# Another job order for each of the five engines of a fused adaLN attention and feed-forward block

### What does this kernel compute?

```python
mod = (_silu(L0_c) @ L0_wmod).reshape(L0_c.shape[0], 6, 1, -1)
sa, ca, ga, sb, cb, gb = (mod[:, 0], mod[:, 1], mod[:, 2], mod[:, 3], mod[:, 4], mod[:, 5])
ga = (2 * (ga >= 0) - 1) * jnp.maximum(jnp.abs(ga), 0.25)      # gb the same way
...
h = _layernorm(x, axis=-1) * (1 + ca) + sa                     # x: 16 x 1024 x 256, f32
x = x + ga * attention(h)      # 16 heads of 16 channels, causal, softmax with the row's maximum, then WO
h = _layernorm(x, axis=-1) * (1 + cb) + sb
x = x + gb * ffn(h)            # 8 groups: (h @ W1.T + b1) @ W2.T + b2, no activation between
```

### What was edited?

Only the five strings change. No instruction is added or dropped: PE's string has the same number of every letter, except that 80 maxima jobs each are now written M and N, where 78 were M and 82 N (the two name the same job with its two head tiles in the order 0, 1 or 1, 0). The letters that matter below: on PE, `M`/`N` scores for the maxima, `E` scores for the exponentials, `V` the products with v_ones, `v` `q` projections, `z` the heads of the last passes picked from the output, `w` the output product (of the last half in two pieces by channels), `c`/`T` transposes of the second norm (`T` for the last half, two tiles each), `f` a piece of the feed forward, `K` one product that nobody reads, issued behind the last copy of the attention output. On DVE, `R` reads the next PSUM bank (a maximum, a residual), `S` the statistics of two tiles of the last half, `C` their normalisation. On POOL, `e` the inverse root for `C`, `Y` the bias added to two tiles.

```diff
--- before.py
+++ after.py
@@ -95,34 +95,34 @@
 EXP_END = [sum(len(exp_slots(i)) for i in range(n + 1)) for n in range(STEPS)]
 
 PE_ORDER = """
-GvMMvaaNvMMMNvNrmMEEMEEENqqEMNqqEENVrMEEqqEMMGMEvvMEENVEENVrENEEVNEvNEvqqNENEVEEEMVEEMaEMVVrEMEE
-NEPMNPENEMEVNEEPMEENPNVENEEVEENVraMENVVENEEEMEVEEMVEENqqNEEVEEMENqqNEEVENMEEVEEMEMEVEEENNavvNEEV
-rMaqMEqNEVNEEEMVENVEENvvMEEVMEEMvvNEqqEEMNqqEEMVEEMEVrEMMEEVEEEMVMEENqqEMEVEMEEwEEwEEVVMEEwEEwME
-EqqMEEMVENEEVrNENEEVNEEqqEMEMVrEEMVENEEMEVEENEVENEEbEENEVENEMEVEENVrENEEVNEEENVENEEMEVNEEEVEMEcE
-MVrVENEENvvEMEVEEMEEMEVEEMrVENEEVNEEEMVEENEVEEMEVEMEVEMcNEEVENEEMEEVrENEEVVNEEEffEMEEVMEEEMVEMEM
-EEVEVNEEMEVNEEEVNENEEVrNEEEffEEENEMEVEEENVEMEENVEMEEVENEENVEEwwEENEVNEEEwwEENVEEMEVrMEENEVEMEEVE
-ENEVEMEVVEENEMVEENEVEEEMNEEVENEEVEENEwEEEwccrVVEEEfwEEwEEEfEEVVEEfEEfEEVEEEzEEVEEVEEEzEEEVVVEEzV
-VczKwwcwwffffTKKKTffffK
+vGvNaMMvNNaMvMMrmMMEEqNqMEENqqMEEVrMEEqqEENNvvEEMVEENvvMEENGMEEMVrVEEMqqENEMEVEEEMVrENEEMaNEEVVE
+EMPMNPNEENEVMEEPNNPNEEEMVMEEVVrEMEaNEENVEENEVEEMEVVEMEqqEMMEaEMEVNEEqqEEMVEENEMVEENrVNEEENVEEMvv
+NEENqqaMEENVEEMEVVNEENvvNEEVMEEMqqMEvvEMENqqEENVEMEEVEENNEVEENrVEMEEMqqENEVEEENwEEwEEVVMEEwEEwEE
+NqqNEENVEMEEVrMENEEVMEEqqEMEVrMEENEVEEMEVEMENEEVEENVENEEbENEENVEENVrENEEVMEEENVEENEMEVEEEMVENEcM
+EVEMEVEMEvvMEEVrEMEMEEVEENEVEMEVrNEEEMVEENEVEENVENEVEENcMEEVENEMEEVrEMEEVVMEEEffEEENVEMEEMEVEENE
+NEVEMVEEMEVNEEVNEEENVrEMEEffEMENEEVEENEVENEENEEVEEMENVEEVNEEwwEEMVENEEVEENEwwEEMEVrEMNEEVEEENVEM
+EMEEVEEVVENNEEVEMEEEMEVEENEVEEMEVEMEEwcEEwcrVVEEEwfEEEwEEVVEEfEEzEEVEEfEEEVEEzEEVEEfEEEVEEVVEEzV
+VczwwcwwfffTfKKTffffKKK
 """
 ACT_ORDER = """
-XdXXHdXXXdHXXXXXXhXXXXXXXhXXXXXXXXXXXXhXXoXXXXXXXXXXXXXXXXoXhHXXXXXXXXXXXXXXXoXXHXXXXXXXoXXXXXXX
-XhXXXhXXXXXXXXXXXXXHXXXHXXXXXXXXXohXXXXXXXXXXXXXXXXXXXXhXXhXXXXXXXXXXXXXXXoXXhXXXXXXXXXXXXXXXXXX
-hXXXXXXXXXXXXXXXoXXXXXXXXXXXXXXXXXXXXXXXXXXoXhXXXXXXXXXXXXXXoXXXXXXXXXXXoXXXXXXXXXXXXXoXXXXXXXXX
-XXXXXoXXXXXXXXXXXXXXXXXXXXXXXXXXXXXXoXXXXXXXXXXXXXXXXXXXXXXXXXoXXXXXXXXXXXXXXXXXXXXXXXXXXXXXXXXX
-XXoXXXXXXXXXXXXXXXXXzXXzXXXX
+dXXXHdXXXHdXXXXXhXXXXXXhXXXXXXXXXXXhXXXXoXXXXXXXXXXXXXXXXhXXHoXXXXXXXXXXXXXoXXXXXHXXXXXXXXoXXXXX
+XhXXXXXXXXXXXHXXXhXXXXXXXXXXXXXXoHXXXXXhXXXXXhXXXXXXXXXhXXXXXXXXXXXXXXXXXXXXhXXoXXXXXXXXXXXXhXXX
+XhXXXXXXXXXXXXXXXoXXXXXXXXXXXXXXXXXXXXXXXXXoXXXXXXXXXXXXXXXXoXXXXXXXXXXXXoXXXXXXXXXXXXXXoXXXXXXX
+XXXXXoXXXXXXXXXXXXXXXXXXXXXXXXXXXXoXXXXXXXXXXXXXXXXXXXXXXXXXXXoXXXXXXXXXXXXXXXXXXXXXXXXXXXXXXXoX
+XXXXXXXXXXXXXXXXXXXXzXXzXXXX
 """
 DVE_ORDER = """
-BlFlRRRRRRRgRxBxRxxRRRXRRRRgRRRxRRRRRRgRxRRRRRRxRRxRRRXRiRRnRRgRRRRRRgRtRRRiRRRRtRinRRRRRRRRRRin
-RRRgRRRRtRRRRRRRtntRtRtytRRiRRRyRRRyRRRRRRRRyRRYRRRRRRRRRRiRiRRRRRRRRRRRRnRRRRiRiRRRRRRRRRnRRiRR
-RRRRRRRRRiRiRnyRyRRyRRRRRRRyRYRiRRRnRRyyRRyyYiRRRRRSRSCCRRRR
+BBlFRlRRRRRxRxRgRxRRRRxRXRRgRRRRxRRxRRRxRRRRRRRgRRxRiRRXRRRnRRRRRRRRgRRRRigRnRRRRRRRRtRRRRRRitRR
+RgRRRinRRRRRRRtttRRtRytnytRRyRRRiRyRRRYRRRRRRRRRRRRRRiRRRRRRRRRRRRRRRRRRnRiRRRRRRRRRRRRiRnRRiRRR
+RRRRRRiRRRRiyRnRRyRRiRyRRyRRiYRRRRRniRyRyyyRYRRRRRRSRCSCRRRR
 """
 POOL_ORDER = """
-ZLZnZLknlIklknkkkNnZlkkZglkgkZkLknkkZIkLkZlNkknLkglLknlkldkdkkllnknkklkgnJOnkkkkgkknkAkklkkkkknk
-kkkkknkdkdkknkkkkgdgJdOnkkAkkgJOkkkgkdgAeeYY
+ZZZLnLknllkIZkknkNknklklkkkLkZnkZIkkkLNglnkZgLkklZkLlnlklkddkgknnlklJkkknOlnkkgkkknkkkkkkkgkAknk
+kkkkdknkkkkdnggkkkkdJOdknkkkAJOkdkgkgkgAeeYY
 """
 SP_ORDER = """
-dxddnWxWsnsqlUnoWsRnpsWoluRnpoiqWUpiopisnqjsolijspujjuunslsoqinsnpqlujRosRpnoniupuioujnsponliqjo
-jpiouuniupjpojiinjpOjunopijiujuOO
+xddWWnxdWnssqlnosnUWpquosipnlunoWsjRiopsolpUqjisijuujpnssnlqsnlopqiounospijnosnqpijuonlRopnjiuup
+ijRoujipipunoijpujuouujpniOjiRjOO
 """
```

### What did one profiled run look like?

How to read it: one execution, slowest core, us unless ns; L and a number is a source line. 1 busy time by engine, 2 the same in 40 slices (tenths; PEclk the granted TensorE clock), 3 DMA queues, 4 the chain that set the end, 5 groups by cost and what they waited for, 6 DMA issues and landing times.

```text
span 286.5 us, 6456 instructions; the slowest of 8 cores (283.3 to 286.5 us)
## 1 busy us (share of the span) xinstructions
PE 277.2 (97%) x2118; PEld 123.3 (43%) x2118; DVE 244.8 (85%) x752; ACT 201.5 (70%) x419; POOL 127.7 (45%) x209
## 2 busy tenths in 40 slices
PE   8799999999999999999999999999999999999995
PEld 2647444446443253424333343352325223554674
DVE  4759999999999999998999999989898997056692
ACT  2034256876389878798879899988788788698221
POOL 5104427297381563254234748431250347617741
PEclk9889999999999999999999999999999999999999
DMA  5925256765813126625317802525111040114004
GB/s 98 323 81 162 87 140 204 166 192 162 210 41 85 40 63 168 166 74 145 96 57 149 241 14 70 169 63 152 53 42 57 6 127 0 40 21 132 0 3 146
DMA packets 30013, 30.41 MB, mean 106 GB/s; under 512 B 7580, under 2 KB 24988, under 8 KB 29980
## 3 DMA queue, kind: packets, MB, share of 16 engines
q1 hardware_dynamic: 29020, 29.26, 37.2%
q10 hardware_dynamic: 960, 0.74, 0.8%
HBM read 17.55 MB, written 10.60 MB: 98 GB/s over the span
## 4 chain that ended last, share of the span: by engine, by line
PE 80%; DVE 9%; ACT 4%; DMA 3%; issue 2%; ACTq 1%; SPq 0%; DVEq 0%
PE ps_out L714 23%; PE ps_exp L683 16%; PE ps_max L664 11%; PE ps_max L770 10%; PE ps_exp L761 6%; DVE scratch L1171 4%; PE ps_exp L790 3%; ACT probs L1004 3%; DMA hT_c<-in_wmod 3%; PE ps_exp L906 3%; PE ps_exp L725 2%; PE ps_max L803 1%; PE ps_max L829 1%; PE ps_max L714 1%; DVE stage L1191 1%
## 5 line engine op out<-in xcount | busy, mean ns | idle before, releaser
L1004 ACT ACTIVATE probs<-ps_exp 128x512 f32<-128x512 f32 (+2 forms) x320 | 156.7, 560 | 22.8 <-PE ps_exp L683 21.0
L1171 DVE CUSTOM_DVE_ANT_0 scratch<-ps_max,causal 128x128 bf16<-128x128 f32 (+3 forms) x256 | 109.6, 484 | 2.5 <-PE ps_max L664 1.7
L1178 DVE TENSOR_REDUCE mx_low<-ps_max 128x2 f32<-128x1024 f32 x64 | 76.5, 1217 | 3.3 <-PE ps_max L664 2.3
L714 PE MATMUL ps_out<-probs,v_ones 128*32 128x512 f32 (+3 forms) x768 | 77.5, 484 | 0.2
L683 PE MATMUL ps_exp<-q_stack,k_stack 64*128 64x512 f16 (+3 forms) x384 | 76.4, 328 | 0.9 <-ACT probs L1004 0.3
L664 PE MATMUL ps_max<-k_stack,q_stack 62*128 62x512 f16 (+3 forms) x384 | 66.1, 328 | 1.2 <-DVE mx L1171 0.9
L1422 POOL TENSOR_SCALAR_AFFINE_SELECT probs<-probs 128x512 f32<-128x512 f32 x64 | 40.3, 635 | 49.4 <-ACT probs L1004 49.2
L683 PEld LDWEIGHTS ps_exp<-q_stack,k_stack 64*128 64x128 f16 x384 | 24.9, 94 | 59.1 <-ACT probs L1004 45.0
L664 PEld LDWEIGHTS ps_max<-k_stack,q_stack 62*128 62x128 f16 x384 | 19.0, 94 | 31.3 <-issue 13.7
L714 PEld LDWEIGHTS ps_out<-probs,v_ones 128*32 128x32 f32 x768 | 16.7, 108 | 24.3 <-issue 17.3
L1445 POOL TENSOR_TENSOR rstd<-rstd,exponent 128x4 f32<-128x4 f32 (+1 forms) x9 | 9.0, 1003 | 31.2 <-DVE rstd L1214 31.2
(11 more groups left out here) (123 smaller groups left out, 302.7 us busy)
## 6 DMA issues: line engine op xcount, KB each, us to landing
qk_parts<-stage SPq DMA_DIRECT2D x36, 128.0 KB, 2.4
outputs<-o_raw SPq DMA_DIRECT2D x14, 256.0 KB, 2.3
xa<-in_x SPq DMA_DIRECT2D x6, 512.0 KB, 6.0
q_stack<-qk_parts SPq DMA_DIRECT2D x12, 192.0 KB, 3.5
k_stack<-qk_parts SPq DMA_DIRECT2D x12, 192.0 KB, 3.8
w<-in_w SPq DMA_DIRECT2D x2, 1024.0 KB, 6.8
o_num<-outputs SPq DMA_DIRECT2D x14, 128.0 KB, 2.7
o_rden<-reciprocals SPq DMA_DIRECT2D x14, 128.0 KB, 3.1
```

What stands on the lines that cost most here:

```text
L714: last = nc.tensor.matmul(bank[32 * h:32 * h + 32, first:end], v_ones[:, b, j, at:at + 32], probs[:, n % RING, h, first - HALF + width:end ...
L1004: nc.scalar.activation(probs[:, n % RING, at:4:2, 0:width] if heads > 1 else probs[:, n % RING, at, 0:width], act_bank("E", i)[:, 0:heads ...
L1171: ins = nc.vector.tensor_tensor_reduce(scratch[:, first // 2, x, at:at + width], ps_max[:, first + x, at:at + width], causal[:, HALF - wid ...
L1178: nc.vector.tensor_reduce(mx_low[:, p % 2, :, evens[0], t], ps_max[:, first:first + 2, 0:width], AX_X, ALU.max).then_inc(dve_read, 1)
```

### How fast was the old version?

| what | value |
|---|---|
| median of 3 runs | 286.95 us (286.5 to 287.02) |
| the profiled execution | 288.18 us, its longest span 286.5 us (core 5) |
| spans of the 8 cores | 283.3 to 286.5 us |
| granted TensorE clock, means of the cores | 0.992 to 1.000 |
| PE busy | 277.2 us, 97% |
| DVE busy | 244.8 us, 85% |
| ACT busy | 201.5 us, 70% |
| POOL busy | 127.7 us, 45% |

### What was predicted before the run?

The prediction took PE to bound the kernel, with DVE nearly as busy through the middle. From 286.95 us it took 1.2 us for hidden waits and added 0.8 us for the tail: 286.55, rounded to 286.6 us, range 284.5 to 289.3.

### Faster or slower?

Run time went up by 1.1%.

The changed kernel took 290.7 us against 287.0 us (290.71 and 286.99 as medians). The ratio is 1.0106, 95% interval 1.0074 to 1.0138: about 3 us slower. The forecast was 286.6 us with a range to 289.3.

A forecast was written before the change was run, and what follows sets the result against it.

The forecast's parts named there:

- the tail: At the kernel's end: second normalisation of the last half waits 0.73 us longer, about 0.8 us with issue, all lost.
- the hidden waits: Weight loads of exponential scores wait 45.0 us for ACT in 95 places; better pairing gains 1.2 us, an estimate.
- the two ends: Visible PE idle of 9.3 us, of which 3.0 us in the first 20 us and 3.3 us behind 265 us.
- the product taken out: Product K ahead of the last output product goes: worth at most 0.2 us, mostly hidden by the chain through DVE.
- the earlier transposes: First transposes of the last half come earlier, but its feed forward stays behind the second ones on PE: nothing back.
- A few more full banks: New middle pairs scores no better and meets more full banks: 1.5 us lost, with 0.8 us in the tail 289.2 us.

### Why was the prediction wrong?

The main cause of the outcome is at the front. Around 24 us TensorE now waits 1.8 us for VectorE's normalisation of the second half of the tokens, and its clock falls to half for 3.4 to 6.8 us behind that wait. With nothing but GpSimd's memsets put back in their old places, the kernel took 0.9996 of the time before (0.9961 to 1.0032), where the full change took 1.0106. On one chip, the slowest of the four cores of the first die ended at 285.0 us before the change, at 285.3 with the memsets put back, and at 287.2 with the memsets as changed and only the last orders of TensorE and VectorE put back.

**The forecast took only the tail and the hidden waits for variable.** Its step was that all that a reordering can move is hidden waiting and the two ends, and it then summed the tail and left out the front. It noted 3.0 us of visible idle time in the first 20 us, gave no reason to put the front at nothing, and had no term for the clock. This is the step that failed; in its place the runs showed 1.4 us of delay on every core, and 1.0 to 2.8 us of lost clock on most. The first letters of the strings show the three parts: a second `B` ahead of `F`, three `Z` in a row, one maxima job instead of two ahead of the first `a`.

**What the front cost.** The wait grew to 1.79 us, where the kernel with the memsets put back has 0.36 us: 1.4 us of delay. Filling the wait with products that nobody reads kept the clock and left this delay: first-die cores at full clock then ended at 285.1 us, against 283.7 with the memsets back, 1.4 us again. The lost clock is read from the transposes behind the wait to the first exponential. That took 13.4 us in the two cores of the changed kernel that kept their clock (4 and 7), and the same in every first-die core with the wait filled or the memsets alone put back. It took 14.4 to 15.0 us in the five cores with 3.4 us at half clock, and 16.1 us in core 0 with 6.8 us: 1.0 to 1.6 and 2.8 us lost. The spans of whole cores agree: 286.1 against 284.8 us, with and without one stretch, same kernel and chip. As the time is that of the slowest core, and 6 of 8 cores lost some clock here, it nearly always holds such a loss. The kernel before isn't free of it: cores 2 and 5 had a stretch of 3.4 us at half clock between 11 and 16 us, and core 5 was its slowest.

**Why a memset on one engine slows another.** One normalisation took about 0.4 us alone and 1.11 us beside a memset of 1.09 us; of the four in the row, three were that long (the row's median is 1113 ns, with one memset 434 ns). The Trainium skill, page "SBUF — State Buffer", section "Who interferes with whom", says that VectorE and GpSimd share a port pair, that a `tensor_scalar` in one of its two-port modes takes it, and that "Whoever issues first gets the shared pair for the whole instruction; the other fully blocks". The trace agrees, as the slow ones last as long as a memset; which mode they ran in, no row shows.

**What the wait is made of.** On core 0, counted from the start of the inverse root that the normalisation needs, the normalisation ended at 3.76 us before the change and at 5.40 us after it: 0.25 us from the later start behind the second weight split, and 1.39 us from the two more memsets beside it. TensorE, with one maxima job less ahead of the transposes, was ready for them at 3.66 us instead of 3.92. Together that turns 0.16 us to spare into a wait of 1.79 us. The three memsets in a row, put alone into the kernel before, cost nothing that the ratio shows (0.9993, 0.9954 to 1.0033): the normalisation starts earlier against them, two memsets slow it and not three, it takes 2.86 us, and TensorE waits 0.46 us. With the later start and the earlier transposes but the memsets put back, the wait is 0.36 us and the clock stays, too. The split and the transposes were not tested one by one; their shares are read from the rows. The 1.79 us is followed by the lower clock in 6 of 8 cores; why cores 4 and 7 kept theirs with the same wait stays open. The Trainium skill, page "TensorE: Matmul & The Clock Gate", section "What's actually happening", says that the clock follows from how busy the engine has been of late. The trace of core 0 agrees: a granted clock of 0.50 right behind the window with 1.95 us of work in 4 us, and 1.00 there when the wait was filled.

**The loss reaches the end whole.** The medians of the 8 cores seem to say otherwise: the first exponential came 3.9 us late, the 61st 1.2 us, the last one 1.6 us. But the new order has its first exponential later by itself, with nothing lost. Times of single cores, in us:

| kernel | first transposes to first exponential | first to last exponential | last exponential to end |
|---|---|---|---|
| before | 11.6 to 12.1 | 228.1 (one 228.5) | 20.2 to 20.4 |
| changed | 13.4, 14.4 to 15.0, 16.1, by lost clock | 225.5 to 225.6 (one 226.9) | 20.7 to 20.9 (one 21.1) |
| changed, whole front as before | 11.6 to 12.1 | 227.0 in four, 228.3 to 228.6 in four | 20.7 to 20.8 |
| changed, wait filled, first die | 13.4 | 225.5 to 225.6 (one 226.4) | 20.7 to 20.8 |
| changed, memsets and tail back | 13.4 (one 13.6) | 225.5 to 225.6 (one 226.5) | 20.2 (one 20.5) |

The new order takes 1.7 us more up to the first exponential and 2.6 us less from there to the last. With its front, nothing of a late front is taken up on the way: the 225.6 us is the same behind 13.4, 14.9 and 16.1 us. Core 7 of the changed kernel lost no clock and still ended at 286.8 us, as it lost 1.3 us between the 61st and the 121st exponential; why stays open.

**The tail: right in kind, too large.** The forecast had the second normalisation of the last half 0.8 us later, since the first one (0.73 us) now stands ahead of the second statistics. It is 0.5 us: 12.90 us from the last exponential to the end of that normalisation, 12.35 us with the tail put back. Two instructions in a row take 0.65 us from start to start, not 0.73, and GpSimd's inverse root between them took 0.70 us instead of 0.80. That the product taken out and the earlier transposes give nothing back held as far as it was tested: the end of the kernel moved by the same 0.55 us as the second normalisation.

**The middle: a gain of about the forecast size, for another reason.** The forecast put 1.2 us of gain on fewer hidden waits of the weight loads for ScalarE. It called that 3% of 45 us, which would be 1.35, and had no row for it. Those waits stayed at 45.7 us against 45.0 in the same 95 places, and ScalarE's own waits for the scores grew from 21.0 to 24.7 us. Yet between the first transposes and the last exponential the new order takes 0.9 us less (2.6 less 1.7), and with both memsets and tail put back, first-die cores at full clock ended 0.6 us earlier than before the change. That the size is near 1.2 us is luck. The interval of the ratio (0.9926 to 1.0008) doesn't show the gain, and which moves make it stays open.

**The range.** "A few more full banks" was the strongest way to slower and gave 289.2 us. The slower outcome came another way, by idle time early in the kernel and the clock behind it.

### What carries over to other kernels?

When only the order of work changes, compare the first and last jobs of each engine letter by letter and lay the trace's times beside them: here the time from the first to the last exponential was the same 225.6 us whatever had been lost in front of it. Keep GpSimd's memsets away from VectorE's work on SBUF that another engine is about to wait for, since the cost falls on an instruction whose own order hasn't changed: with only the memsets moved, the normalisation went from 2.14 to 2.86 us. A new wait of TensorE can cost its own length and as much again in clock: here 1.4 us of delay, and 1.0 to 1.6 us for one stretch at half clock. Where the wait can't be removed, filling it with spare products gives back the clock and not the delay. Time a stretch that ought to be alike in all cores, such as 13.4 us here, before comparing whole times: it was steady to 0.3 us in the first-die cores that lost no clock, where the cores' starts scatter by 3 us.

### What did the runs show of the hardware?

Clock lost early stays lost: 1.0 to 1.6 us for 3.4 us at half clock and 2.8 us for 6.8 us, a little under the 1.7 and 3.4 us that half of it would be if TensorE had worked all through (an estimate from these lengths). A wait of 1.78 us was followed by half clock in 6 of 8 cores of the changed kernel, and waits of 0.36 and 0.46 us in none of the profiled executions.

On one of the three chips the second die had a granted clock of 0.81 for 4 to 10 us between 19 and 30 us in all four profiles taken there, also where TensorE was busy all the time. Core 4 of the changed kernel with the wait filled, columns as in the earlier trace rows:

```profile
13.00:19.00 6.00, 6.00 (x15) 2.66 (x14) 4.22 (x15) 1.17 (x2) 0.00 (x0) 1.00 0.38 130
21.00:27.00 6.00, 6.00 (x31) 3.32 (x29) 5.57 (x16) 1.76 (x3) 3.46 (x5) 0.81 0.60 172
60.00:66.00 6.00, 5.86 (x65) 2.88 (x58) 5.92 (x19) 5.67 (x15) 2.56 (x4) 1.00 0.25 71
```

The first die of the same chip showed none of it, and neither did the chips of the other profiles. It isn't an effect of idle time: the work is 6.00 us of 6 in that window and in the one ahead of it. With the memsets put back, cores 6 and 7 showed it once more, for 4.5 us from 74 us on. The Trainium skill, page "TensorE: Matmul & The Clock Gate", section "Seeing it yourself", tells of a peak-current limiter that takes a whole die to 13/16 of the clock (0.81) once three of its cores run dense matmuls, and holds it while the load lasts. The level agrees, and so does the whole die between 19 and 30 us. That it is held doesn't agree here: it ended by 30 us, though TensorE was 5.86 us busy of 6 from 60 to 66 us at 1.00, and at 74 us only two cores had it. In the kernel before, the cores of the second die ended 1.6 us later than those of the first on that chip (medians 285.6 and 284.0 us), which is why cores of the first die are compared above.
